# Whole-row V and Q products in the first three chunks, the first chunk's among the K tiles, and the FFN moved to late chunks

**Trace summary.** How to read it: one execution, slowest core, us unless ns; L and a number is a source line. 1 busy time by engine, 2 the same in 40 slices (tenths; PEclk the granted TensorE clock), 3 DMA queues, 4 the chain that set the end, 5 groups by cost and what they waited for, 6 DMA issues and landing times.

```text
span 779.3 us, 34159 instructions; the slowest of 8 cores (770.3 to 779.3 us)
## 1 busy us (share of the span) xinstructions
PE 611.2 (78%) x14464; PEld 464.9 (60%) x14464; DVE 391.8 (50%) x737; ACT 572.6 (73%) x659; POOL 238.6 (31%) x346
## 2 busy tenths in 40 slices
PE   0999766788798888878888767887777878877773
PEld 0888654677676776655565555555555556655552
DVE  2887611564555556563444465423676351465452
ACT  2666420245455656689999987999898899999993
POOL 2677410111222222432122242311444230233332
PEclk9999987999999999999999998999999899999998
DMA  8799620111011112422022223211233211223121
GB/s 253 236 221 264 195 90 8 22 23 40 19 37 36 36 37 63 101 73 64 17 64 64 73 74 84 63 43 39 83 110 83 92 30 43 64 85 110 58 70 43
DMA packets 31413, 62.52 MB, mean 80 GB/s; under 512 B 3360, under 2 KB 14624, under 8 KB 31264
## 3 DMA queue, kind: packets, MB, share of 16 engines
q1 hardware_dynamic: 27712, 56.64, 25.1%
q0 software_dynamic: 3120, 3.15, 2.7%
q10 hardware_dynamic: 432, 0.56, 0.3%
HBM read 49.32 MB, written 8.39 MB: 74 GB/s over the span
## 4 chain that ended last, share of the span: by engine, by line
ACT 34%; PE 29%; issue 17%; DVE 9%; DMA 5%; POOL 4%; SPq 0%; DVEq 0%; POOLq 0%; ACTq 0%
ACT eT L687 33%; PE pm L707 17%; PE sT L742 4%; PE O L815 4%; PE sT L793 3%; DMA xst<-x 3%; DMA w8s<-wk 1%; DVE z L614 1%; DVE v_aug L599 1%; DVE mv L573 1%; DVE qT L605 1%; ACT th L680 1%; PE pm L727 1%; DVE oS L634 1%; POOL z L530 1%
## 5 line engine op out<-in xcount | busy, mean ns | idle before, releaser
L687 ACT ACTIVATE eT<-sT 128x1024 bf16<-128x1024 f32 (+1 forms) x576 | 505.1, 978 | 146.0 <-PE sT L793 144.2
L793 PE MATMUL sT<-qT,kT 64*128 64x512 bf16 (+3 forms) x1152 | 222.9, 368 | 74.1 <-ACT eT L687 59.3
L815 PEld LDWEIGHTS O<-v_aug,eT 64*128 64x128 bf16 x8448 | 218.0, 95 | 60.0 <-issue 27.4
L815 PE MATMUL O<-v_aug,eT 64*128 64x65 bf16 x8448 | 234.2, 191 | 19.6 <-issue 7.4
L793 PEld LDWEIGHTS sT<-qT,kT 64*128 64x128 bf16 x1152 | 71.9, 94 | 138.8 <-issue 128.9
L538 POOL TENSOR_SCALAR_AFFINE_SELECT eT<-eT 128x256 bf16<-128x256 bf16 x128 | 57.4, 450 | 310.2 <-ACT eT L687 310.2
L707 PE MATMUL pm<-w8s,xqT 64*128 64x256 bf16 x1024 | 101.5, 270 | 5.7 <-issue 2.8
L707 PE MATMUL pm<-xnT,Wq 64*128 64x256 bf16 x1024 | 91.3, 278 | 11.7 <-PE pm L707 3.5
L634 DVE TENSOR_REDUCE oS<-O 128x260 f32<-128x520 f32 x64 | 44.7, 698 | 85.5 <-PE O L815 84.9
L707 PE MATMUL pm<-Wv,xnT 64*128 64x256 bf16 x1024 | 70.5, 278 | 14.7 <-PE pm L707 5.1
L550 POOL TENSOR_TENSOR xnT<-xnT,xres 128x512 f32<-128x512 f32 x32 | 45.4, 1418 | 109.9 <-DVE xnT L624 99.0
(11 more groups left out here) (41 smaller groups left out, 436.0 us busy)
## 6 DMA issues: line engine op xcount, KB each, us to landing
xst<-x SPq DMA_DIRECT2D x32, 512.0 KB, 9.8
x<-x SPq DMA_DIRECT2D x32, 512.0 KB, 4.6
xres<-xr SPq DMA_DIRECT2D x32, 256.0 KB, 3.4
out<-xnT SPq DMA_DIRECT2D x32, 256.0 KB, 2.3
qT<-qT SPq DMA_DIRECT2D x64, 64.0 KB, 2.0
Wq<-wk SPq DMA_DIRECT2D x2, 512.0 KB, 9.2
w8s<-wk SPq DMA_DIRECT2D x2, 512.0 KB, 11.1
Wv<-wv POOLq DMA_DIRECT2D x1, 1024.0 KB, 22.6
```

Source lines behind the costliest of these rows:

```text
L687: a.activation(eT[u % NE][:, used], sT[u % 2][:, used], AF.Exp, scale=0.125).then_inc(s_exp, 1)
L793: ins = t.matmul(sT[u % 2][:, base + o:base + 512], kT[64 * r:64 * r + 64, at:at + 2, :].rearrange("p a m -> p (a m)"), qT[64 * r:64 * r + ...
L815: ins = t.matmul(O[:, r, 65 * it:65 * it + 65], eT[u % NE][64 * r:64 * r + 64, base + 128 * it:base + 128 * it + 128], v_aug[64 * r:64 * r ...
```

**Old kernel.**

| | before |
|---|---|
| time, median of 3 (lowest, highest) | 779.08 us (778.72, 780.81) |
| profiled execution, its own time / its span | 781.64 us / 779.3 us |
| TensorE busy (matmul) | 611.2 us, 78% |
| ScalarE busy | 572.6 us, 73% |
| VectorE busy | 391.8 us, 50% |
| GpSimd busy | 238.6 us, 31% |
| spans of the 8 cores | 770.3 to 779.3 us |
| mean granted TensorE clock, by core | 0.958 to 0.974 |

**Reference program.**

```python
xn = layernorm(x)                                  # x: (4, 4096, 1024) f32
q, k, v = split(xn @ qkv_weights)                  # viewed as (-1, 2048, 3*1024), 16 heads of 64
s = softmax(causal(q @ k.T / 8)) @ v
amax = max(|xn|) per row; xq = round(xn / (amax/127)).astype(int8)
z = (xq @ weight_q.T) * (amax/127) * weight_scale + bias
out = x + s * silu(z)
```

**Modification.** V and Q groups of chunks 0 to 2 become whole: eight matmuls of 128 rows and 512 columns into one bank, alternately the two of pm. The first chunk's eight are placed behind K tiles 20 to 23 (V) and 27 to 30 (Q) and use the banks of the tile O, which the products with V use later. The remaining V, Q and FFN groups keep their form. Each bank's next writer now waits for that bank's own last reader, with a semaphore for each kind. FFN groups per chunk go from 0, 0, 1, 3, 5, 7, 8, 8 to 0, 0, 0, 2, 4, 6, 8, 12, and the last chunk's are due 12 units before its end. The pace is counted in groups, and several places ask for a distance from the last group. At the start ScalarE runs one tiny activation, the Wk casts are placed behind the first normalisations, and the first K tile waits for each quarter of Wk by itself. The Wv, Wq, w8 and constant loads come at tiles 8, 16, 28 and 31 (before 6, 11, 16 and 20).

```diff
-FFN = (0, 0, 1, 3, 5, 7, 8, 8)
+WHOLE = 3
+FFN = (0, 0, 0, 2, 4, 6, 8, 12)
...
+    def banks(self):
+
+
+
+        self.bank, self.before = {}, {}
+        last, turn = [None] * 4, 0
+        for e in self.seq:
+            if e[0] not in ("tr", "v", "q", "xt", "f"):
+                continue
+            key, part = self.split(e)
+            if e[0] == "tr":
+                at = (e[1] % 2,)
+            elif e[0] in ("v", "q") and part is None:
+                turn = 1 - turn
+                at = (turn + 2 if key in self.soon else turn,)
+            elif part in (None, (0, 0)):
+                at = (0, 1)
+            else:
+                continue
+            self.bank[key] = at[0]
+            self.before[key] = sorted({last[b] for b in at if last[b]}, key=str)
+            for b in at:
+                last[b] = key
...
-                  ("stats", 0), ("norm", 0), ("cast",), ("stats", 1), ("norm", 1), ("tr", 0), ("stats", 2),
-                  ("stats", 3), ("norm", 2)):
+                  ("stats", 0), ("norm", 0), ("tr", 0), ("cast", 0), ("stats", 1), ("norm", 1), ("cast", 1),
+                  ("tr", 1), ("cast", 2), ("cast", 3), ("stats", 2), ("stats", 3), ("norm", 2)):
             add(e)
+
+        soon = {20 + j: ("v", j) for j in range(4)}
+        soon.update({27 + f: ("q", 0, f) for f in range(NPAIR)})
+        self.soon = set(soon.values())
...
+            if i in soon:
+                add(soon[i])
+            for at, kind in ((8, "wv"), (16, "wq"), (28, "w8"), (31, "cst")):
...
+        def add(e, by, after=-1):
+            if e not in self.soon:
+                whole = e[0] in ("v", "q") and (e[1] // 4 if e[0] == "v" else e[1]) < WHOLE
+                groups.append({"e": e, "w": 0.45 if e[0] == "xt" else 1.75 if whole else 2.0, "by": by,
+                               "after": after, "half": not whole})
+
         for c in range(NC):
             for f in range(NPAIR):
-                by = min(at[c, 2 * f, 0] - 5, at[c, 0, 2 * c + 1] if f else NU)
                 before = NPAIR * c + f - NQ
                 after = self.ends[before // NPAIR, 2 * (before % NPAIR) + 1] if before >= 0 else -1
-                groups.append({"e": ("q", c, f), "w": 16.0, "by": by, "after": after})
+                add(("q", c, f), min(at[c, 2 * f, 0] - 5, at[c, 0, 2 * c + 1] if f else NU), after)
             for j in range(4):
-                by = at[c, 0, 2 * c + (j in (1, 2))]
-                groups.append({"e": ("v", 4 * c + j), "w": 16.0, "by": by, "after": -1})
-        dues = [at[c, 0, 0] + NH * (2 * c + 2) * (j + 1) // FFN[c] - 4 for c in range(NC) for j in range(FFN[c])]
+                add(("v", 4 * c + j), at[c, 0, 2 * c + (j in (1, 2))])
+        dues = [at[c, 0, 0] + (NH * (2 * c + 2) - (12 if c == NC - 1 else 0)) * (j + 1) // FFN[c] - 4
+                for c in range(NC) for j in range(FFN[c])]
         for n, by in enumerate(dues):
-            after = self.ends[self.token(n) // 4, NH - 1] + LAG if n >= 4 else -1
-            groups.append({"e": ("xt", n), "w": 2.0, "by": by - 6, "after": -1})
-            groups.append({"e": ("f", n), "w": 16.0, "by": by, "after": after})
+            add(("xt", n), by - 6)
+            add(("f", n), by, self.ends[self.token(n) // 4, NH - 1] + LAG if n >= 4 else -1)
...
+            if g["half"] and e[0] != "xt":
+                open_group.extend(e + (half, k) for half in (0, 1) for k in range(8))
+            elif e[0] == "xt":
                 all_later(("pl", "pn", "pm", "pq"))
-                open_group.append(e)
+                seq.append(e)
+                now["end"] = now["u"]
+                prepare(e[1] + 1)
             else:
-                open_group.extend(e + (half, k) for half in (0, 1) for k in range(8))
+                seq.append(e)
+                have.add(e)
+                now["whole"] = now["u"]
...
+            if now["end"] > u - (2 if g["half"] else 1) or g["half"] and now["whole"] > u - 2:
+                return False
             return g["after"] < u
...
+                if open_group:
+                    credit -= 0.125
+                    step()
+                    continue
+                g = next((g for g in groups if may(g, u)), None)
+                if g is None:
+                    credit = min(credit, 0.5)
+                    break
+                if not g["half"] or g["e"][0] == "xt":
+                    if credit < g["w"] / 2:
                         break
-                    g = next((g for g in groups if may(g, u)), None)
-                    if g is None:
-                        credit = min(credit, 2.0)
-                        break
-                    begin(g)
-                if credit < weight(open_group[0]):
-                    break
-                credit -= weight(open_group[0])
+                    credit -= g["w"]
+                begin(g)
...
+        b = plan.bank[key]
+        return O[:, b - 2, :] if b >= 2 else pm[:, b, :]
...
+                v.wait_ge(s_v, plan.at(*key) + 1)
+                if part is None:
+                    v.tensor_copy(v_aug[:, i, :, 0:64], psum(key).rearrange(
+                        "p (h e) -> p h e", h=8)).then_inc(s_vev, 1)
...
+        a.wait_ge(s_half, 1)
+        a.activation(warm[:], nhalf[:], AF.Identity)
...
+                        if i == 0 and m == 0 and k % 2 == 0:
+
+                            t.wait_ge(s_wkc[k // 2 % 2], k // 4 + 1)
...
+                done = {"v": s_v, "q": s_q, "f": s_f}[e[0]]
+                if part is None:
+                    for k, (left, right) in enumerate(operands):
+                        ins = t.matmul(psum(key), left, right, start=(k == 0), stop=(k == 7))
+                    ins.then_inc(done, 1)
+                else:
+                    half_rows(part, halves - 1, *operands[part[1]], done)
...
                 if u == 0:
                     t.wait_ge(s_ones, 1)
+                    for key in sorted(plan.soon):
+                        wait_out(key)
```

More of the change, by code:

```diff
@@ L58, in __init__, with split, ended @@
         for e in self.seq:
-            kind = e[0]
-            if kind in ("q", "f", "v") and e[-2:] != (1, 7):
+            key = self.ended(e) if e[0] in ("v", "q", "f") else e
+            if key is None:
                 continue
[L62 to L65, removed]
+            for name in (e[0],) + (("gate",) if e[0] in ("gt", "gm", "out") else ()):
                 self.place[name, key] = count.get(name, 0)
                 count[name] = count.get(name, 0) + 1
-            if kind == "xt":
-                self.place["turned", key] = count.get("nth", 0) % 2
+        self.banks()
+    @staticmethod
+    def split(e):
+        n = 3 if e[0] == "q" else 2
+        return e[:n], e[n:] or None
+    def ended(self, e):
+        key, part = self.split(e)
+        return key if part in (None, (1, 7)) else None
+    def banks(self):
[4 more added lines that the diff above has]
+                continue
+            key, part = self.split(e)
+            if e[0] == "tr":
[11 more added lines that the diff above has]
+                last[b] = key
     def at(self, *key):
         return self.place[key[0], key]
-    def bank(self, *key):
-        return self.place["bank", key]
     def pieces(self, u):
@@ L168, in second_part @@
         outs = []
-        now = {"u": -1, "end": -9}
+        now = {"u": -1, "end": -9, "whole": -9}
         def later_upto(upto):
@@ L212, in begin @@
             e = g["e"]
[L213 removed]
+            if g["half"] and e[0] != "xt":
+                open_group.extend(e + (half, k) for half in (0, 1) for k in range(8))
+            elif e[0] == "xt":
                 all_later(("pl", "pn", "pm", "pq"))
[L215 to L217 removed]
+                seq.append(e)
+                now["end"] = now["u"]
+                prepare(e[1] + 1)
+            else:
+                seq.append(e)
+                have.add(e)
+                now["whole"] = now["u"]
         def step():
             e = open_group.pop(0)
[L221 removed]
+            key, part = self.split(e)
+            if e[0] == "f" and part == (0, 7):
                 all_later(("th", "gate"))
             seq.append(e)
[L224 to L228, removed]
+            if part == (1, 7):
+                have.add(key)
                 now["end"] = now["u"]
@@ L472, in sync_program @@
                                 in_=rows(xr_h, NC - 1, n)).then_inc(s_xr[m % 2], 16)
-            elif e[0] == "q" and e[-2:] == (1, 7):
+            elif e[0] == "q" and plan.ended(e):
                 c, f = e[1:3]
                 p, n = qplace(c, f)
-                s.wait_ge(s_free, plan.bank("q", c, f) + 1)
+                s.wait_ge(s_qev, plan.at("q", c, f) + 1)
                 for r in (0, 64):
@@ L493, in pool_program @@
                 g.dma_start(**weights(Wv, wv_h)).then_inc(s_wv, 16)
[L494 to L497, removed]
+            elif e[0] == "cast" and e[1] % 2 == 1:
+                j = e[1]
```

(71 more changed lines are left out.)

74 lines of the change are left out of this document (31 added, 43 removed).

**Predicted.** TensorE was taken to limit until roughly the middle chunks, then the exponentials on ScalarE, with the seam the largest term. The sum was 779 - 18 - 7 - 8 - 3 + 9 + 4 = 756 us, range 744 to 770 us.

**After the run.** The edit saved 3.1% of the run time.

| | before | after |
|---|---|---|
| time, median (lowest, highest) | 779.72 us (778.72, 780.81) | 755.67 us (755.1, 788.5) |
| ratio after / before | | 0.9689, 95% interval 0.9669 to 0.9708 |
| profiled execution, its span on the slowest core | 779.3 us | 754.1 us |
| TensorE / ScalarE busy | 611.2 / 572.6 us | 603.9 / 579.2 us |
| mean granted TensorE clock, by core | 0.958 to 0.974 | 0.947 to 0.960 |

The 788.5 us belongs to an execution with disturbed cores and is left out of the ratio. The kernel became 3.1% faster, 24 us.

A forecast was written before the change was run, and what follows sets the result against it.

The forecast's parts named there:

- The seam, 18 us: From 105.5 to about 142 us, behind the K tiles: moving eight Q and V groups among the K tiles gains 18 us.
- The price of a group: Whole V or Q group on TensorE: estimated 1.8 us, so eight among the K tiles add about 14.5 us there.
- Chunks 1 and 2, whole groups, 7 us: In chunks 1 and 2, sixteen whole groups save about 0.4 us each and some waits for the bank: 7 us.
- one of the rivals: Switches between 128-row and 64-row matmuls eat the whole groups' saving; part of the 783 us case, slower given 0.06.
- FFN, 8 us saved early, 2.6 + 6 us lost late: Four fewer FFN groups in chunks 2 to 5 gain 8 us; four more in the last chunk cost 2.6 and 6 us.
- the starved exponentials: Last chunk: 13 us more TensorE work, where it is already 81% busy, priced at 6 us of loss on the exponentials.
- Start and end, 3 us: At the kernel's start and end: may give 3 us.
- Fast early chunks also meet ScalarE's limit sooner: Early chunks that became faster reach ScalarE's limit sooner: 4 us lost.
- The feared other side: Last two chunks limited by TensorE, twelve FFN groups stalling scores: 18 us lost late, 783 us; slower by over 0.3% given 0.06.

**Why the prediction was right, and where its terms were not.**

The prediction was 756 us and the measurement 755.7. The main cause of the measured outcome is the seam behind the K tiles, the stretch in which the first chunk's eight V and Q groups were worked off one after another with hardly any exponentials beside them. With these eight groups put back in the old form behind the K tiles (and the sixteen of the next two chunks in the old form too) and all the rest of the change kept, the kernel took 784.5 us (ratio 1.0034 to before, where the change has 0.9689). With the seam closed and the other groups in nearly the old order, it took 765.4 us (0.9776). The lengths of the chunks say the same: at the end of chunk 0 the changed kernel is 26.3 us ahead of the kernel before, with one group more done, and the other seven chunks take 601.8 us, before 601.3 us. Three steps close the seam:

- Form: whole groups of 128 rows, still behind the K tiles and in one bank, took 770.5 us, a step of 0.0191 or 15 us. The form is not all that this step holds. In the old form the second Q group came later in the list and the scores waited 3.35 us for a second swap of Q's halves, and with whole groups there is no such wait; chunk 0 ended 13 groups instead of 11, which spared chunk 1 some; and the clock over 105 to 142 us was 0.82 instead of 0.74. No run separates these. Sixteen groups of chunks 1 and 2 changed form in the same step, but they alone made no difference (755.5 against 755.7 us).
- Banks: two banks in turn instead of one brought it to 761.7 us, 7 us. An eviction no longer stands between two groups: a group took 1.73 us instead of 2.83 us, and seven of them make 7.7 us. The clock over 105 to 142 us rose from 0.82 to 0.91 of 2.4 GHz; it was 0.77 in the kernel before. Of the two levels, 1.2 and 2.4 GHz, the wait for the swap left TensorE at the lower one for a while: sixteen of the small matmuls took 2.05 us there and 1.06 us at full clock.
- Place: among the K tiles it was 755.7 us, 5 us more.

How the steps of the prediction fared:

**The seam, 18 us.** The forecast took 36.5 us behind the K tiles, left 4 us of units there and added 14.5 us among the K tiles. The mechanism was right and the size about right. Of the 26.3 us by which the changed kernel is ahead at the end of chunk 0, 5.9 us are K tiles that end sooner for another reason (the start and the loads), which leaves about 20 us. The runs with the seam closed or open bound it less narrowly, at 17.5 us with the others in the old order and 27 us with the even spreading beside it. The forecast left the lower clock and the second swap out of its arithmetic. The price of a group was right: I estimated 1.8 us, and in the trace of the changed kernel the matmuls of a whole group start 1.73 us before those of the next instruction group (72.80 to 74.53 us in the timeline below), 1.83 us in the chain. The Trainium skill, "TensorE: Matmul & The Clock Gate", section "Back-to-back issue gap", gives N/2.4 + 2.5 ns for an isolated warm matmul; eight of 512 columns would be 1.73 us by it, and the trace agrees. The Trainium skill's sustained figure of about 131 ns for 512 columns, in the same section, does not fit: 1.73 us are 216 ns each. Eight such groups add 13.8 us among the K tiles, where 14.5 were forecast, and yet the first exp moved only from 112.0 to 114.1 us. The 7.2 us between the last K product and the first score became 1.0 us. The K tiles themselves became 5.9 us faster by an earlier start and, as the traces read, by loads that stall them less (TensorE had waited 4.8 us there for normalised tiles, and then run at 0.79 of its clock).

```profile
72.80 1.90 PE L845 MATMUL O<-Wv,xnT 128*128 128x512 bf16 x8
...
74.53 0.61 PE L789 MATMUL pm<-idb_s,xnb 128*128 128x128 bf16 x8
```

**Chunks 1 and 2, whole groups, 7 us.** Measured: nothing, 755.5 us with half groups there. The step that failed is to price a group's saving in TensorE's time as if nothing else limited. In chunk 2 of the changed kernel ScalarE is busy 41.0 of 43.8 us, and there a saving on TensorE has nothing to shorten. In chunk 1 that reason does not hold, since ScalarE is busy only 25.8 of 40.0 us and TensorE 33.4; with half groups the chunk took 37.8 us instead of 40.1. Why the form brings nothing there is open. The Trainium skill, "TensorEngine Tiling (Array Packing)", section "Key Properties", says that changing the tiling mode drains TensorE; by that rule the whole groups could have cost time between the 64-row products, one of the rivals. What this case shows is a whole group that follows 64-row scores in the chain without a gap (113.91 and 114.39 us), and no difference in the whole.

**FFN, 8 us saved early, 2.6 + 6 us lost late.** Both terms were too small by more than half. With the old counts the kernel took 750.7 us instead of 755.7: chunks 2 to 6 were 19.5 us longer together and the last chunk 20.9 us shorter (119.7 instead of 140.6). By the host's list the last chunk then ended three groups fewer (four FFN groups fewer, one Q group more), so an FFN group cost at least 5.2 us in it, not the 3.2 us of a group on TensorE. The growth of the last chunk is time in which ScalarE waited for scores: 22.3 us in the changed kernel, 3.2 us with the old counts, 0.8 us before. So the starved exponentials, priced at 6 us, were the mis-sized term. What the forecast left out is the order of VectorE: transposes placed right behind an FFN group wait until VectorE has evicted it, and VectorE first works off the gate and the next tile's quantising. In the last chunk TensorE waited 10.0 us for this in the changed kernel, and not at all with the old counts or before. Over all chunks it was 31.3, 19.0 and 3.6 us, and with the spreading alone in the kernel before already 17.8 us, so these waits come with the spreading as much as with the shift. That they cost the extra time is read from the traces; no run removed them.

**Start and end, 3 us.** The start gave it: with no whole groups and nothing of the first chunk among the K tiles, the first exp came at 109.0 us instead of 112.0, although the first swap then took longer (7.3 us of waiting for it instead of 5.0). Every test of the changed kernel has this start. At the end, from the last exp on, it was 12.8 instead of 13.3 us. The last FFN group is due 12 units earlier, yet the list ends it only behind the last unit in both kernels, since the pace is computed over groups not yet begun and is zero once the last has begun. The chain of waits of the changed kernel shows it, with the last sixteen of its matmuls behind the last exp:

```profile
739.53 1.18 ACT eT L748
...
741.12 0.25 PE O L888 x15
...
741.66 1.06 PE pm L769 x16
742.89 0.76 DVE z L672
743.79 1.27 POOL z L581
```

**"Fast early chunks also meet ScalarE's limit sooner", 4 us lost.** This stood for the largest movement and was not seen as one. The new rule ends 56 groups instead of 35 in chunks 4 to 7, because credit no longer piles up while a group keeps its distance: chunks 1 to 3 became 60 us shorter and chunks 4 to 7 60 us longer. Alone in the kernel before, the spreading gives 784.9 us (1.0063, slightly slower). On top of the closed seam, the kernel that spreads took 751.8 us and the one in nearly the old order 765.4 us. That would be 13 us for the spreading, but the latter kernel took 13.8 us more than the kernel before in chunks 2 and 3 for the same number of groups, and both of them pace their groups with other weights than the kernel before. So what the spreading is worth beside a closed seam is open, between nothing and 13 us.

**The sum.** The forecast had 36 us of gains and 13 us of losses. Measured were about 20 us for the seam, 6 us for K tiles that end sooner, nothing for the form in chunks 1 and 2, and 5 us lost to the FFN shift (20.9 us late against 19.5 us early in the chunks' lengths, with the rest in the other chunks and in how far the slowest core lies behind the others); the remainder of the 24 us, some 3 us, is within what the spreading may have given. The mechanism of the largest term was right and its size nearly so. That the total came within 1 us was luck: 7 us of gain that did not exist and a loss by the FFN shift of 5 us instead of 1 stood against a start worth twice the forecast, the forecast's 4 us of loss in fast early chunks, and a movement of 60 us between chunks that was not seen and summed to nothing. The feared other side, the last chunk limited by TensorE, came true in part: the last chunk did grow by 23 us, but what the seam and the shorter early chunks won was more.

**What to carry to other kernels.**

Look for the stretch between two phases in which one engine works off preparations and the others stand still: there every eviction between two groups counts in full, and behind a wait of several us TensorE's first products run at the lower clock. Alternate banks and the use of a bank that is free until later close it, while whole groups between other work brought nothing. A change in a greedy schedule has to be read group by group from the list before its terms are priced, and a group moved to the end costs what it makes the in-order engines wait, not its own time (at least 5.2 us for 3.2). A chunk-by-chunk table is worth more than the total: here it shows the whole gain at the end of the first chunk, and 60 us that only changed place.

**What the runs showed of the hardware.**

- The granted clock fell with the wait of 5 to 7 us for the swap and not with the evictions' pauses of about 1 us: in the kernel before it was 0.50 from 113 to 121 us with 4.97 of 8 us busy, and 1.00 from 129 to 142 us with 8.56 of 13 us busy. It came back sooner where the work behind the wait had no pauses. With the groups whole and behind the K tiles in one bank, the swap's wait was followed by two groups of eight matmuls that took 3.61 and 3.59 us, and then by groups of 1.90 us; with two banks in turn only the first group was slow (3.4 us).
- With the transfers of weights placed among those of the tokens, a stage that TensorE otherwise filled had gaps: at 310 GB/s TensorE was busy 7.78 of 10 us, and the clock was 0.79 in the 8 us behind it. On the eight cores TensorE was busy 25.3 to 27.3 of the 30 us from 60 to 90 us, and with the transfers later 28.6 to 30.0 us; no run moved the transfers alone.
- In the section "HAM oscillation — how this bites in real kernels" of "TensorE: Matmul & The Clock Gate" the Trainium skill reports a kernel in which double-buffering PSUM gave no further gain. Here two banks in turn gave 7 us for groups that follow each other with nothing between. Whole groups in alternate banks between other work gave nothing. That the gain stands only where nothing else fills the eviction fits both, but no run tests it by itself.
